# Five opening loads of a decoder kernel packed into two

### Which function is being tuned?

```python
x = layernorm(x + attn(x, q_w, q_b, k_w, k_b, v_w, v_b, l_w, l_b))
# attn: q = x q_w + q_b; k = x k_w + k_b; v = x v_w + v_b
#       softmax(q k^T / sqrt(64)) over the query axis (axis=2), times v, then l_w, l_b
x = layernorm(x + xattn(x, ctx_1024, ctx_1024, deltas, mask, Wq, Wk, Wv, Wo, time_bias_weight))
# xattn: scores * 0.25 + time bias from cumsum(deltas) + mask; softmax over keys; times v; Wo
x = layernorm(x + ffn(x, W_fc, W_proj))
# ffn: y = relu(x W_fc)^2 W_proj; 5 steps of a leaky spiking unit on y; spikes / 5
```

### What was edited?

The host lays the first piece behind the first group's input and the query and key biases, in one array of 528 + 512 columns, and the second and third piece side by side in another of 1024 columns. The tile first_sb and the tile pT now lie in one tile, so that each of the two arrays is fetched by one transfer: 520 KB and 512 KB in place of 264, 256, 256 and 256 KB. The consumer of a piece waits for the transfer that carries it. Every engine keeps the order of its calls.

```diff
--- before.py
+++ after.py
@@ -48,6 +48,8 @@
 
 X2_BUFS = 3
 X_COLS, QKB_COLS = DC * T, 2 * PAIRS
+FIRST_COLS = X_COLS + QKB_COLS
+WITH_FIRST, PACKED = 1, 3
 ROWS = 2 * XD
 TERMS = 3
 SIDE_COLS = DC * D + DC * P + DC * D
@@ -90,7 +92,7 @@
     return max(value, 0)
 
 
-def decoder_layer(nc, first, x, xT, cT, consts, mask, weights, v_b, side, out):
+def decoder_layer(nc, first, x, xT, cT, consts, mask, second, weights, v_b, side, out):
     with ExitStack() as ctx:
         def sb(name, shape, dt=F32):
             return ctx.enter_context(nc.sbuf_tensor(name, [P, *shape], dt))
@@ -133,7 +135,8 @@
         kmask_sb, tbw_sb = const(2), const(1)
 
 
-        first_sb = sb("first_sb", [X_COLS + QKB_COLS])
+        arrivals = sb("arrivals", [FIRST_COLS + 4 * REP * P])
+        first_sb = arrivals[:, 0:FIRST_COLS]
         x_raw = first_sb[:, 0:X_COLS].rearrange("p (c t) -> p c t", c=DC)
         qkb_sb = first_sb[:, X_COLS:X_COLS + QKB_COLS].rearrange("p (k s) -> p k s", k=2)
         x_hi, x_lo = sb("x_hi", [DC, T], F32R), sb("x_lo", [DC, T], F32R)
@@ -159,7 +162,7 @@
         q2_hi, q2_lo = sb("q2_hi", [DC, T], F32R), sb("q2_lo", [DC, T], F32R)
         p_sb = sb("p_sb", [2, REP, P])
         negmax2, sums2, rsum2 = (sb(n, [2, REP]) for n in ("negmax2", "sums2", "rsum2"))
-        pT = sb("pT", [4, REP * P])
+        pT = arrivals[:, FIRST_COLS:].rearrange("p (n c) -> p n c", n=4)
         o2T = sb("o2T", [G, 2, P])
         x2 = sb("x2", [X2_BUFS, G, D])
 
@@ -233,6 +236,13 @@
         EARLY_FREE = max(i for i, slot in enumerate(SLOT) if slot < len(EARLY)) + 1
         raw_loaded = [sem(f"raw_loaded{i}") for i in range(len(RAW))]
 
+        def landed(i):
+            if i < WITH_FIRST:
+                return x_loaded, 16
+            if i < PACKED:
+                return raw_loaded[SLOT[WITH_FIRST]], 16
+            return raw_loaded[SLOT[i]], 16 * (USE[i] + (SLOT[i] >= PACKED or SLOT[i] == SLOT[WITH_FIRST]))
+
         def piece_count(name):
             return PIECE_ORDER.index(name) + 1
 
@@ -270,7 +280,7 @@
                 if USE[i]:
                     before = max(e for e in range(i) if SLOT[e] == SLOT[i])
                     sp.wait_ge(w_split, before + 1)
-                sp.dma_start(RAW[SLOT[i]], weights[i]).then_inc(raw_loaded[SLOT[i]], 16)
+                sp.dma_start(RAW[SLOT[i]], weights[i - PACKED]).then_inc(raw_loaded[SLOT[i]], 16)
 
             def mask_in(g):
                 sp.wait_ge(tb_ready, past(g - 1))
@@ -286,7 +296,11 @@
                 sp.dma_start(x_raw[:, :, :], xT[g]).then_inc(x_loaded, 16)
 
             def first_in():
-                sp.dma_start(first_sb[:, :], first).then_inc(x_loaded, 16)
+                sp.dma_start(arrivals[:, 0:FIRST_COLS + PIECE], first).then_inc(x_loaded, 16)
+
+            def second_in():
+                lo, hi = FIRST_COLS + WITH_FIRST * PIECE, FIRST_COLS + PACKED * PIECE
+                sp.dma_start(arrivals[:, lo:hi], second).then_inc(raw_loaded[SLOT[WITH_FIRST]], 16)
 
             def value_bias_in():
                 sp.dma_start(vb_sb[:, :], v_b).then_inc(vb_loaded, 16)
@@ -339,7 +353,7 @@
                 for r in (jp, 2 + jp):
                     stack_rows(q_stack[:, r], r, q2_lo, q2_hi, (0, 1, 1), q_stacked[jp])
 
-            first_in(); piece(0); piece(1); piece(2); value_bias_in(); piece(3); piece(5); piece(4); piece(6)
+            first_in(); second_in(); value_bias_in(); piece(3); piece(5); piece(4); piece(6)
             piece(7); piece(8); piece(10); piece(15); piece(11); piece(9); piece(12); piece(16); constants_in()
             x_parts_in(1); piece(13); piece(14); side_in(); residual_in(0); context_in(0); piece(18); piece(19)
             mask_in(1); piece(17); context_in(1); mask_in(0); keys_sent(0); piece(22); piece(20); x_parts_in(2)
@@ -663,7 +677,7 @@
             act.preload_act_table_set("natural_log_exp_and_others")
 
             def weight_hi(i):
-                act.wait_ge(raw_loaded[SLOT[i]], 16 * (USE[i] + 1))
+                act.wait_ge(*landed(i))
                 act.copy(PARTS[i][0], RAW[SLOT[i]]).then_inc(w_hi, 1)
 
             def x_part(g):
@@ -1217,8 +1231,10 @@
         "cT": groups_T(ctx_1024),
     }
     masks = np.asarray(mask_BxS2_ff1).reshape(every, G, P)
+    pieces = [of_kind[name[:-1]][int(name[-1])] for name in PIECE_ORDER]
     repeated = {
-        "weights": np.stack([of_kind[name[:-1]][int(name[-1])] for name in PIECE_ORDER]),
+        "second": np.concatenate(pieces[WITH_FIRST:PACKED], 1),
+        "weights": np.stack(pieces[PACKED:]),
         "v_b": np.broadcast_to(np.asarray(L0_attn_v_b).reshape(H * HD), (P, H * HD)),
         "side": np.concatenate([tiles(w).reshape(P, -1) for w in (L0_xattn_Wq, wk, wo)], 1),
     }
@@ -1226,7 +1242,7 @@
     shares = []
     for core in range(CORES):
         own = slice(core * GROUPS, (core + 1) * GROUPS)
-        share = {"in_first": np.concatenate([xT[core * GROUPS].reshape(P, X_COLS), qk_b], 1)}
+        share = {"in_first": np.concatenate([xT[core * GROUPS].reshape(P, X_COLS), qk_b, pieces[0]], 1)}
         share |= {f"in_{name}": np.ascontiguousarray(a[own]) for name, a in split.items()}
         share["in_consts"] = np.ascontiguousarray(np.concatenate(
             [tril, np.eye(P, dtype=np.float32), lb, tiles(L0_xattn_Wv).reshape(P, DC * KV * XD), delta[core],
```

### Where does the old version spend its time?

The page is one execution under the profiler, slowest core; times in us unless marked ns, Lnnn a source line. Parts: engine busy times, 40 slices in busy tenths (PEclk is TensorE's granted clock), DMA queues, the critical chain, the costliest instruction groups (busy, mean ns, idle before and its releaser), DMA issues.

```text
span 255.8 us, 6207 instructions; the slowest of 8 cores (255.1 to 255.8 us)
## 1 busy us (share of the span) xinstructions
PE 241.8 (95%) x2098; PEld 218.0 (85%) x2098; DVE 162.7 (64%) x565; ACT 203.1 (79%) x764; POOL 84.6 (33%) x82
## 2 busy tenths in 40 slices
PE   8989989999999999999999999999999999997970
PEld 8888979899988999888987889989989898887960
DVE  2467435567434784556498825447885877897996
ACT  3599968667859999889699799989998799963531
POOL 7002432112023333413403434616256564653000
PEclk9999999999999999999999999999999999999996
DMA  7976960487133010035605100740014400010021
GB/s 155 301 245 136 295 117 3 60 284 130 23 125 83 3 42 3 0 102 131 145 0 149 39 1 20 172 143 1 3 37 110 103 0 4 0 45 0 3 81 42
DMA packets 12127, 21.32 MB, mean 83 GB/s; under 512 B 1856, under 2 KB 2624, under 8 KB 12096
## 3 DMA queue, kind: packets, MB, share of 16 engines
q1 hardware_dynamic: 12096, 20.93, 31.1%
HBM read 14.63 MB, written 3.15 MB: 69 GB/s over the span
## 4 chain that ended last, share of the span: by engine, by line
PE 77%; DVE 7%; ACT 7%; DMA 3%; issue 3%; POOL 1%; SPq 1%; ACTq 0%; DVEq 0%; POOLq 0%
PE bank_y L368 14%; PE bank_qk L363 13%; PE bank_pt L363 7%; PE bank_scores L447 6%; PE bank_hc L458 6%; PE bank_pt L541 5%; PE bank_hc L363 4%; DMA pT<-in_weights 3%; PE bank_qk L517 3%; PE bank_scores L532 3%; PE bank_qk L379 2%; PE bank_pv L558 2%; PE bank_pv L567 2%; ACT p_sb L761 2%; PE bank_qk L486 2%
## 5 line engine op out<-in xcount | busy, mean ns | idle before, releaser
L1131 POOL TENSOR_TENSOR p_sb<-p_sb,rsum 128x512 f32<-128x512 f32 x32 | 34.5, 1081 | 53.8 <-DVE rsum L974 53.8
L761 ACT ACTIVATE p_sb<-p_sb,negmax 128x128 f32<-128x128 f32 x128 | 49.7, 394 | 1.6 <-DVE negmax L967 1.2
L708 ACT ACTIVATE e_sb<-bank_scores,negmax 128x128 f32<-128x128 f32 x128 | 45.0, 384 | 5.6 <-DVE negmax L899 5.6
L1108 POOL TENSOR_TENSOR vn<-v_sb,rsum 128x512 f32<-128x512 f32 x16 | 18.0, 1124 | 84.8 <-DVE rsum L905 83.9
L967 DVE CUSTOM_DVE_ANT_0 p_sb<-bank_scores,tbias 128x128 f32<-128x128 f32 x128 | 29.1, 286 | 11.4 <-PE bank_scores L532 5.8
L708 ACT ACTIVATION_READ_ACCUMULATOR e_sb<-bank_scores,negmax 128x1 f32 x128 | 28.6, 224 | 0.0
L899 DVE TENSOR_REDUCE negmax<-bank_scores 128x8 f32<-128x1024 f32 x16 | 19.5, 1216 | 8.4 <-PE bank_scores L447 8.4
L761 ACT ACTIVATION_READ_ACCUMULATOR p_sb<-p_sb,negmax 128x1 f32 x128 | 24.5, 192 | 0.0
L768 ACT COPY pT<-bank_pt 128x512 f32<-128x512 f32 x28 | 16.5, 589 | 4.7 <-PE bank_pt L541 4.7
L447 PE MATMUL bank_scores<-q_sb,k_sb 64*128 64x128 f32 x256 | 18.6, 284 | 0.3 <-ACT k_sb L699 0.2
L447 PEld LDWEIGHTS bank_scores<-q_sb,k_sb 64*128 64x128 f32 x256 | 15.6, 187 | 3.8 <-issue 2.4
(11 more groups left out here) (220 smaller groups left out, 724.6 us busy)
## 6 DMA issues: line engine op xcount, KB each, us to landing
k_stack<-k_rows SPq DMA_DIRECT2D x12, 256.0 KB, 4.4
q_stack<-q_hi SPq DMA_DIRECT2D x32, 64.0 KB, 2.0
x<-in_weights SPq DMA_DIRECT2D x6, 256.0 KB, 7.3
pT<-in_weights SPq DMA_DIRECT2D x5, 256.0 KB, 6.1
r_sb<-in_weights SPq DMA_DIRECT2D x5, 256.0 KB, 8.4
h_sb<-in_weights SPq DMA_DIRECT2D x4, 256.0 KB, 9.0
x_res<-in_x SPq DMA_DIRECT2D x4, 256.0 KB, 2.9
c_raw<-in_cT SPq DMA_DIRECT2D x4, 256.0 KB, 3.7
```

The lines of the kernel that those rows point to most:

```text
L708: last = act.activation(e_sb[:, s, hh, b, :], SS[:, hh, s * T + b * P:s * T + (b + 1) * P], ACT.Exp, bias=negmax1[:, hh, s, b:b + 1], accu ...
L761: last = act.activation(p_sb[:, j % 2, h, :], p_sb[:, j % 2, h, :], ACT.Exp, scale=-1.0, bias=negmax2[:, j % 2, h:h + 1], accum_out=sums2[ ...
L1108: pool.tensor_tensor(vn[:, :, :].rearrange("p b (h d) -> p b h d", d=HD), v_sb[:, half, :, unit * D:(unit + 1) * D].rearrange("p b (h d) - ...
L1131: pool.tensor_tensor(p_sb[:, j % 2, :, :], p_sb[:, j % 2, :, :], rsum2[:, j % 2, :].unsqueeze(2).to_broadcast([P, REP, P]), ALU.mult)\
```

### How long did it take before?

| | before |
|---|---|
| time, median of 3 runs (lowest to highest) | 257.84 us (257.69 to 259.18) |
| time of the profiled execution | 257.61 us |
| its span (slowest core; the cores lie from 255.1 to 255.8) | 255.8 us |
| PE busy | 241.8 us (95%) |
| ACT busy | 203.1 us (79%) |
| DVE busy | 162.7 us (64%) |
| POOL busy | 84.6 us (33%) |
| data moved | 21.32 MB, 12127 packets |
| mean granted TensorE clock of the cores | 0.990 to 0.994 |

### What did the forecast say?

The prediction took the first 13 us, where the change acts, as bound by arrivals, with TensorE 95% busy afterwards. It added 0.3 us to 257.8 us for 258.1 us, range 257.0 to 259.0, with 93% for within 1%.

### Faster or slower?

The edit cost 0.51% of the run time.

The change made the kernel slower by half a per cent. In 20 runs it took 259.81 us in the median (258.29 to 261.63), against 258.66 us (257.35 to 262.03) for 20 runs of the kernel before on the same chip; the ratio is 1.0051 with a 95% interval of 1.0028 to 1.0074, about 1.3 us. Ratios, and the medians and counts in the table of experiments, leave disturbed runs out (among them every run more than 1.5% above the fastest of its kernel), so a ratio can differ a little from that of the medians.

What follows compares the result with a forecast made beforehand.

Steps and rivals of the forecast that it cites:

- the two arrivals: First 13 us: input with the first piece at about 4.6 us instead of 3.9; second and third piece together at 7.5 to 8.3 us.
- 0 to 0.6 us reaches the end: Second query-key product moves by 0.5 to 1.1 us, partly hidden behind the fourth piece; 0 to 0.6 us lengthens the kernel.
- at about 4.6 us: Input arrives with the first piece, instead of at 3.9 us; costs little, as TensorE's filler products run past 6.25 us.
- The strongest way to the other side: At the start, larger rows and two fewer issues fill weak transfer slices; pieces land up to 1 us earlier, kernel 257.0 us.
- The base: Time of the whole kernel before the change, 257.8 us, to which the forecast added 0.3 us.

### Why was the prediction wrong?

The forecast was 258.1 us (257.0 to 259.0), 0.3 us over the 257.8 us of the kernel before, and within 1%. Slower by less than 1% was right; the size was not: 1.3 us (ratio 1.0051, interval 1.0028 to 1.0074), with 259.81 us outside the range. The steps that failed are the two arrivals, read from one core and taken for all, and the price of the lower clock, left out.

**The main cause.** A consumer now waits until the last byte of a joined transfer is there, and on the core of each pair of neighbours (0 and 1, 2 and 3, and so on) that trails in the opening loads this comes too late to be hidden. From 1 to 3 us the four trailing cores of the profiled run received 69 to 85 GB/s and their neighbours 171 to 185. On the trailing cores the input arrived at 5.7 to 6.0 us in place of 3.5 to 5.0 us and the second piece's cast began at 8.05 to 8.80 us in place of 6.74 to 7.65 us, so the copy of the values, which the next product waits for, slipped from at most 12.3 us to 12.7 to 13.4 us; from there to the end all cores but one took the same 243.2 to 243.7 us. The span of the slower core of a pair rose from 255.8 to 256.5 us in the median, and that of the slowest of eight from 256.7 to 258.0 us. That waiting alone can do it was shown with five transfers kept as before and only the second piece held back until the third was there: the ratio was 1.0077 (1.0039 to 1.0116). With the five transfers and their own waits in the new layout it was 0.9996 (0.9954 to 1.0038).

**The second and third piece in one transfer, "0 to 0.6 us reaches the end": the right mechanism, mis-sized.** The forecast put the second arrival at 7.5 to 8.3 us, from the slowest core of one profile, and took the fourth piece's arrival at 10.84 us as a cover. That cover was the 0.51 us that ScalarE had stood idle before this arrival. On the trailing cores the second piece's cast began at up to 8.80 us, and the cover was used up, because ScalarE copies the queries and keys of the second product ahead of the fourth piece and reached that piece only at 11.4 to 12.2 us. On three of the four trailing cores it was this transfer that the second product waited for. Joined alone, the two pieces raised the slower core of a pair by 0.5 us, with a ratio of 1.0018 that can't be told from none.

**The input in one transfer with the first piece, there "at about 4.6 us" and hidden by the filler products: wrong for half of the cores.** The arrival held on cores 0, 3, 4 and 6 (4.42 to 4.64 us) and failed on 1, 2, 5 and 7 (5.68 to 6.01 us), where the first product moved to 7.06 to 7.39 us from at most 6.58 us. The filler products (products of ones that keep TensorE busy during the first loads), forecast to run past 6.25 us, ended between 5.55 and 6.92 us on the eight cores, and TensorE was idle for up to 1.50 us behind them. On one core of the profiled run, the slowest, the input was what the chain came from. With only the input and the first piece joined, the same split in arrivals was there, 4.1 to 4.4 and 5.6 to 5.9 us, and the ratio was 1.0017 (0.9973 to 1.0062). The forecast read one core, but the time is that of the slowest of eight. The Trainium skill, in "HBM Reference", section "Specifications (TRN2)", says that the two cores of a domain share its bandwidth. By that rule, the arrivals of neighbours should hang together, and the runs agree: neighbours' spans move against each other (correlation -0.43 with the change), and in each pair one is early and one late. The section also gives two cores that stream at once about equal shares. The rows differ from this in the first microseconds, with 171 GB/s on core 0 and 69 GB/s on core 1 from 1 to 3 us. What decides who trails isn't seen in these runs.

**The clock was left out.** The forecast had no term for it. Cores with a mean granted clock of 0.986 or less went from 10 of 560 to 22 of 160. With three more filler products, which shorten the idle stretch before the first product, it was 1 of 88 (2 of 96 over all its runs), the slowest core came down from 258.0 to 257.3 us, and the ratio from 1.0051 to 1.0032. So an estimated 0.5 (by the ratios) to 0.7 us (by the slowest core) of the 1.3 us goes with idle stretches of TensorE that are followed by the 1.2 GHz level, and the late start itself is the rest. This split isn't shown beyond the noise, as the two intervals overlap. In the profiled run of the change no core had a low clock behind the idle stretch at its start. It was seen there with rows of half the length (two cores) and with the context load issued earlier (one core). The page "TensorE: Matmul & The Clock Gate" of the Trainium skill, section "What's actually happening", gives 1.2 GHz as the clock of an idle array. The rows here agree on the level, with 0.50 granted behind 1.9 us without work, but another core kept its full clock behind 3.03 us.

**The strongest way to the other side, "all pieces land up to 1 us earlier".** The fourth piece's cast came 0.2 to 0.5 us earlier on three of the four leading cores, and at the same time on core 0. Core 6 began its value copy at 11.34 us in place of 11.88 and ended at 254.6 in place of 255.2 us. Whether the saved issues, the larger transfers or a neighbour that trails bring this isn't separated, but the gain goes to cores that don't set the time.

**The base.** The forecast added to 257.84 us, the median of three runs; 20 runs of the same kernel gave 258.66 us. Of the miss of 1.7 us, 0.8 us is this, and the range was too narrow for it.

**What stays open.** Each half of the change alone came out at 1.0017 and 1.0018, too near to one for intervals of 0.45% either way to say whether the halves add or make each other worse. Together they open the gap within a pair to 1.6 us, which neither does alone (0.6 and 0.5 us). The second piece held back until the third was there gave 1.0077 with two transfers and 1.0018 with one joined transfer. Their intervals overlap, so how much of the change's own cost is the wait by itself and how much the split between neighbours isn't settled. Rows of half the length (gap 2.35 us, 1.0060) and the context load issued earlier (gap 2.1 us, 1.0070) were not better than the change, and their intervals hold its 1.0051. The slowest core of the change's profiled run (259.2 us) lost 3 us at 34 to 41 us, where TensorE waited 1.90 us for the load of the cross-attention context and the granted clock then fell to 0.50. These 3 us can't be put down to the change, as a core with five transfers, each waited for by itself, had such a wait (1.74 us) and the same low clock. What decides whether an idle stretch brings the low clock is open, as its length doesn't.

### What carries over to other kernels?

Join transfers only where the parts are needed together: what a consumer could start on early now waits for the last byte, and two saved issues of 0.4 us didn't pay for it here, where the transfer engines were mostly busy. On a chip where all cores load at once, read the arrivals on every core, because the time follows the one that trails, and some cores can even get faster while the kernel gets slower. Where a late arrival leaves TensorE idle, add the price of the lower clock behind it, or fill the stretch.

### What did the runs show of the hardware?

- Two neighbouring cores do not get their first data at the same time: with a joined 520 KB transfer one had it at 4.4 to 4.6 us and the other at 5.7 to 6.0 us, in each of the four pairs. With a first transfer of 264 KB the eight cores lay between 3.5 and 5.0 us.
- With these joined transfers one core of a pair received far more than the other from 1 to 3 us, 171 to 185 GB/s against 69 to 85 GB/s, in each of the four pairs. With the first transfer of 264 KB the eight cores received 75 to 156 GB/s.
- An idle stretch of TensorE was followed by a granted clock of 0.50 on six cores, behind 1.59, 1.74, 1.90, 1.93, 2.00 and 2.05 us without work. The low level lasted 3 to 4 us, and once almost 7 us. Other cores kept the full clock behind stretches of 1.95, 2.10, 2.33 and 3.03 us, so the length doesn't tell.
- The fall came after the work had begun again, by 0 to 2 us: between 37.5 and 38.0 us for an idle stretch that ended at 35.8 us, but at once for one that ended at 7.86 us. So the slow products can stand well behind the wait that came before them.
- Sixteen score products took 2.01 us at the 1.2 GHz level, against 1.09 us at the full clock.
